# Moving the first layer norm's statistics chain from inside the next slab to the end of its own slab

### What is the reference?

```python
x  = layernorm(x + attn(x))      # attention over 3 neighbours: s-1, s, s+1
x  = layernorm(x + ffn(x))       # 8 experts, top 2

# attn, with H = 16 heads of 64, D = 1024
xp = x @ Wp.T + bp
q, k, v = ((xp @ Wq.T + bq) * scale), (xp @ Wk.T + bk), (xp @ Wv.T + bv)
scores = einsum('bshd,bsnhd->bshn', q, k[:, idx])       # n = 3
out    = einsum('bshn,bsnhd->bshd', softmax(scores), v[:, idx])
return out @ Wo.T + bo

# layernorm
m = mean(x); v = var(x)
return (x - m) / sqrt(v + 1e-5)
```

### What was edited?

The statistics chain of slab s is recorded at the end of iteration s, behind the x transposition of slab s + 2, and no longer in iteration s + 1 between the exponentials of the softmax and the broadcast. The broadcast and the normalization (`seg_ln1_tail`) stay where they were. For the last slab nothing changes in order.

```diff
         v_e = seg_softmax_a(s)
         g_exp = v_e
         if s >= 1:
-            g_lnact = seg_ln1_stats_tail(s - 1)
             seg_ln1_tail(s - 1)
         seg_softmax_b(s)
         if s + 1 < NSLAB:
...
         seg_ln1_stats_mm(s)
         if s + 2 < NSLAB:
             seg_xt(s + 2)
+        g_lnact = seg_ln1_stats_tail(s)
         g_mb = s_pe.n
-    g_lnact = seg_ln1_stats_tail(NSLAB - 1)
     seg_ln1_tail(NSLAB - 1)
```

### What did one profiled run look like?

How to read it: one execution, slowest core, us unless ns; L and a number is a source line. 1 busy time by engine, 2 the same in 40 slices (tenths; PEclk the granted TensorE clock), 3 DMA queues, 4 the chain that set the end, 5 groups by cost and what they waited for, 6 DMA issues and landing times.

```text
span 3530.7 us, 45385 instructions; the slowest of 8 cores (3511.2 to 3530.7 us)
## 1 busy us (share of the span) xinstructions
PE 2896.3 (82%) x13904; PEld 1339.8 (38%) x13904; DVE 1503.5 (43%) x2890; ACT 791.0 (22%) x1387; POOL 89.4 (3%) x127
## 2 busy tenths in 40 slices
PE   3577778777876499899879999968989987999984
PEld 1254434443541144344324434423434432344431
DVE  0002343334326344454554444455444445444445
ACT  1134334533443111111211111121111111111111
POOL 1000000000000000000000000000000000000000
PEclk9788878887887699999969999968999987899995
DMA  3410100010000533343314424433425341343411
GB/s 50 72 20 12 25 13 16 21 25 13 13 19 13 107 67 53 56 88 59 64 46 107 85 48 73 73 71 72 72 48 88 56 72 48 72 83 61 86 34 48
DMA packets 95063, 189.84 MB, mean 54 GB/s; under 512 B 3640, under 2 KB 11832, under 8 KB 94832
## 3 DMA queue, kind: packets, MB, share of 16 engines
q0 software_dynamic: 77744, 153.38, 25.4%
q1 hardware_dynamic: 17088, 33.56, 2.9%
HBM read 315.05 MB, written 25.17 MB: 96 GB/s over the span
## 4 chain that ended last, share of the span: by engine, by line
PE 59%; DMA 21%; DVE 7%; issue 6%; ACT 4%; DVEq 2%; ACTq 1%; POOLq 0%; POOL 0%; SPq 0%
PE ps_y L884 19%; PE ps_h L1058 17%; PE ps_mm L401 10%; DMA w2e<-w 9%; DMA w1e<-w 7%; PE ps_mm L551 3%; PE ps_f L225 3%; DMA xbt<-xs 2%; PE ps_b L998 2%; DVEq L49 2%; PE ps_s L445 1%; DVE otok L1007 1%; DVE y_acc L916 1%; ACT wbe L503 1%; ACT ln2scr L922 1%
## 5 line engine op out<-in xcount | busy, mean ns | idle before, releaser
L884 PE MATMUL ps_y<-a_sb,w2e 128*128 128x512 bf16 x4096 | 908.6, 383 | 40.0 <-DMA w2e<-w 26.5
L1058 PE MATMUL ps_h<-r1n_ps,w1e 128*128 128x512 bf16 x4096 | 911.8, 384 | 20.9 <-DMA w1e<-w 20.9
L1065 ACT ACTIVATE t1u<-ps_h 128x512 bf16<-128x512 f32 x512 | 305.6, 597 | 1588.7 <-PE ps_h L1058 1564.8
L884 PEld LDWEIGHTS ps_y<-a_sb,w2e 128*128 128x128 bf16 x4096 | 402.0, 99 | 541.3 <-issue 75.4
L1058 PEld LDWEIGHTS ps_h<-r1n_ps,w1e 128*128 128x128 bf16 x4096 | 399.7, 99 | 518.8 <-issue 60.4
L896 DVE TENSOR_TENSOR y_acc<-y_acc,ps_y 128x512 f32<-128x512 f32 x448 | 307.9, 687 | 444.7 <-PE ps_y L884 441.6
L1070 DVE TENSOR_TENSOR t1u<-t1u,ps_gb 128x512 bf16<-128x512 bf16 x256 | 176.1, 688 | 225.5 <-ACT t1u L1065 224.6
L1070 DVE TENSOR_TENSOR t1u<-t1u,ps_b 128x512 bf16<-128x512 bf16 x256 | 176.1, 688 | 187.3 <-ACT t1u L1065 186.2
L1074 DVE TENSOR_TENSOR a_sb<-t1u 128x512 bf16<-128x512 bf16 x512 | 217.6, 425 | 47.7 <-issue 0.9
L998 PE MATMUL ps_b<-id,y_acc 128*128 128x128 f32 x256 | 110.5, 435 | 72.7 <-DVE otok L1007 49.8
L551 PE MATMUL ps_mm<-k_sb,wot_sb 128*128 128x512 bf16 x512 | 141.2, 443 | 31.1 <-DVE pscr L522 24.4
(11 more groups left out here) (151 smaller groups left out, 1707.7 us busy)
## 6 DMA issues: line engine op xcount, KB each, us to landing
w1e<-w POOLq DMA_DIRECT2D x32, 2048.0 KB, 14.2
w2e<-w POOLq DMA_DIRECT2D x32, 2048.0 KB, 14.7
out<-otok SPq DMA_DIRECT2D x32, 512.0 KB, 4.2
xbt<-xs POOLq DMA_DIRECT2D x32, 256.0 KB, 3.8
r1n_hbm<-r1n_stg SPq DMA_DIRECT2D x8, 1024.0 KB, 5.3
r1n_ps<-r1n_hbm SPq DMA_DIRECT2D x4, 2048.0 KB, 15.8
wp_sb<-wp POOLq DMA_DIRECT2D x1, 2048.0 KB, 16.8
wxt_sb<-wqt POOLq DMA_DIRECT2D x1, 2048.0 KB, 17.5
```

The costliest lines, as they stand in the source:

```text
L884: En.matmul(o[:], l, r, start=a, stop=b),
L1058: En.matmul(o[:], l, r, start=a, stop=b),
L1065: va = p.do("scalar", lambda En, o=t1, i_=role.t: En.activation(o, i_[:], AF.Relu), reads=[_h(role.t)], writes=[_h(t1u)], inc=s_act)
```

### What were the times without the change?

| | us |
|---|---|
| time, median of 2 (3527.67 to 3531.08) | 3529.38 |
| profiled execution, its own time | 3532.23 |
| its span on the slowest core | 3530.7 |
| attention stage within the span, about | 250 to 1180 |

### What was predicted before the run?

At the slab boundaries VectorE, not TensorE, was taken to set the pace of the scores once the clock is up. A broadcast 1.6 us earlier at seven boundaries gave 11 us, so 3518 us, between 3503 and 3534 us.

### Faster or slower?

About level: a run takes 0.35% less time than it did.

| | before | changed |
|---|---|---|
| time, median us | 3530.66 (18 executions) | 3520.69 (19 executions) |
| ratio to before, 95% interval | | 0.9965 (0.9956 to 0.9974) |
| profiled execution, its own time | 3532.23 | 3513.65 |
| its span on the slowest core | 3530.7 | 3512.1 |

A program on all eight cores runs some of its executions in a slower state, several per cent longer; the medians hold these too, while the ratios, their intervals and all profiles here are of undisturbed executions alone. The ratio is worth 0.0035 x 3530.66 = 12.4 us (9.2 to 15.5): faster, by a third of a per cent. 11 us had been forecast.

What follows compares the result with a forecast made beforehand.

Steps and rivals of the forecast that it cites:

- The cause: At slab boundaries of the attention stage: TensorE's 7.4 us idle goes, but the moved chain lands before VectorE's score products.
- VectorE executes in order, so the score products start late.: Ahead of the scores: products start at about 509.4 us, and the six VectorE now makes ahead are lost.
- The sum: Per boundary: chain 5.0 us, 24 products 10.7 us, last matmul 0.7 us; broadcast at about 520.8, 1.6 us earlier.
- the count of seven: In the attention stage: seven slab boundaries each gain 1.6 us, 11 us in all.
- The k matmuls cannot gain more: Behind the broadcast: no gain beyond 1.6 us, as exponentials and two broadcast copies precede the k evacuation on ScalarE.
- The way to the other side: At the scores: 32 matmuls at 1.2 GHz take 13.7 us, ending 1.1 us later per boundary; kernel about 3537 us.

### Why was the prediction right, point by point?

- **The cause.** The change trades one TensorE wait per slab boundary for a slightly smaller one. Before, TensorE stood still for 7.4 us behind the scores, while ScalarE and VectorE ran the statistics chain. Now the chain stands ahead of the score products, and TensorE waits 5.85 us for the first of them. With the chain in both places, so that the price stood alone, a boundary took 6.0 us more than before and the kernel 3573.05 us (ratio 1.0103). With the chain ahead of the x transposition, so that the gain stood alone, a boundary took 7.6 us less and the kernel 3487.9 us, in the one execution that can be compared. With the old wait closed the new one costs 5.8 us, and the change keeps the difference: 1.8 us at six boundaries, 1.2 us at the seventh, 12.1 us in all; the ratio of 0.9965 is worth 12.4 us (9.2 to 15.5).
- **"VectorE executes in order, so the score products start late."** Right, and shown: with only the chain's two VectorE instructions moved to GpSimd and ScalarE's part left in place, the scores started at once and the kernel took 3492.23 us (ratio 0.9878).
- **The sum.** Forecast: chain 5.0 us from the last x copy, 24 score products 10.7 us, last matmul 0.7 us, so the broadcast of the mean and deviation 1.6 us earlier. In the boundary whose rows are shown the chain took 509.68 - 504.61 = 5.07 us and the products 519.93 - 509.61 = 10.3 us. The products were mis-sized: the forecast divided a row of four by four, 1.79 / 4 = 0.45 us, while they follow each other at 0.43 us. The broadcast came 522.40 - 520.60 + 0.25 = 2.05 us earlier, counted from the x copy. But in about half of the boundaries VectorE lost some 0.5 us again by waiting for slow score matmuls, a term that the sum put at nothing; the median over six boundaries and eight cores is 1.7 us. So the 1.6 us came out through two misses that nearly cancel, which is luck in the size, not in the mechanism. The same holds for the count of seven: six boundaries gave 0.2 us more than forecast, the seventh 0.4 us less.
- **"The k matmuls cannot gain more."** Right in its result. Before, the first two groups of the k projection (16 matmuls) ran after a pause, at a granted clock of 0.50, which is 1.2 GHz; after, they run at 1.00, and the k matmuls in 390 to 1220 us are busy for 88.1 us in place of 97.7. But ScalarE empties their banks only behind the exponentials of the scores, the two broadcast copies and the softmax's logarithm with its exponential, and TensorE waits 11.5 us there that it did not wait before. From the broadcast to the first v matmul are 16.97 us, 17.07 before (medians): of all that only 0.1 us is left.
- **The way to the other side: scores at half clock throughout, and about 3537 us.** It came in part. All 32 score matmuls of a boundary would have had to be slow; 6 to 14 were, in 48 boundaries over the eight cores. The first of them followed each other at 0.43 us, later ones at 0.21 to 0.22 us. Where 6 to 9 were slow (23 boundaries) VectorE's products set the pace, and the scores took 10.5 to 10.65 us; where 11 to 14 were (25 boundaries) VectorE had to wait for TensorE, 0.48 us in the case shown, and they took 10.9 to 11.1 us. The Trainium skill, "TensorE: Matmul & The Clock Gate", section "Wait — 56ns, not 53.3ns?", gives 426.7 ns from start to start for 512 columns at 1.2 GHz and 215.7 ns at 2.4 GHz; the trace agrees, with 0.43 us and 0.21 to 0.22 us.
- **What stays open.** From the first softmax to the last sums the stage took 868.9 us before and 852.8 after (medians of the cores, one profiled execution each), 16.1 us less, 4 more than the boundaries give. About 2.2 us of that lie in the eight stretches from the weighted sum to the sums, whose mean was 36.98 and 36.70 us and in the other kernels between 36.5 and 37.1, and 1.2 us in the six from the sums to the last x copy, 17.75 and 17.55 us. Nothing in the change bears on these stretches, and no run isolated them.

### What carries over to other kernels?

A chain of small instructions that is moved out of one wait is not free where it lands: look at what each of its engines would have done there, above all the work that an in-order engine did ahead of time (here six products; TensorE then waited 5.85 us for the first). The place to look for is a stretch where all engines of the chain are idle for another reason; here it was the load of x, a few lines further up, and worth 7.6 us a boundary in place of 1.8. And sums of idle time do not settle whether a change gains: here they were 58.0 and 58.4 us, and the gain stood in busy time at another clock. Nor does one boundary: the one shown had its broadcast 2.05 us earlier, the median was 1.7.

### What did the runs show of the hardware?

- GpSimd holds up VectorE beside it. With the chain's two 1x512 float32 instructions on GpSimd, each took 1.25 to 1.55 us by the profile (0.68 us on VectorE), and the 128 score products of VectorE in the buffer `pscr` (128x512 bfloat16) averaged 531 ns over the kernel, where they took 423 ns before; VectorE's other products kept their 420 to 427 ns. The loss is not spread: 14 of the 16 GpSimd instructions met score products, and beside each of the 14 exactly one product took 1.31 to 1.49 us and ended behind the GpSimd instruction (one at 507.38 to 508.65 us, the product at 507.45 to 508.93). The Trainium skill, "GPSIMD Engine Reference", section "Key points", says that GpSimd shares its SBUF interfaces with VectorE, with contention for instructions with two SBUF inputs. The products have two, and the trace agrees. A boundary was 1.3 us longer than in the kernel with the chain ahead of x (57.94 and 56.66 us), most of it between the first score matmul and the broadcast (11.97 and 10.87 us in the boundaries shown), and still the kernel was 1.2% faster than before.
- The granted clock was 0.50 in the pause of TensorE ahead of the scores and 0.53 from 510 to 513.5 us, then 1.00 in the rest of the scores, although these were paced by VectorE and left gaps. In the next boundary it was 0.50 from 626.5 to 632.5 us and 0.98 from there to 638. In this kernel the pause thus cost clock only to the first 6 to 14 matmuls behind it; ahead of the scores, which VectorE paces for most of their time, that was worth at most some 0.5 us, ahead of the k matmuls 1.6 us a boundary of busy time (97.7 and 88.1 us over six).
